# Small-node attention of a fused block: scores issued two units ahead, edge-table sum on VectorE, bias adds and key rounding moved

## The chip, the cores and the metric

One NeuronCore of one Trainium2 chip runs the whole program in one launch. The metric is the device time of one execution in microseconds (us). Engines: PE is TensorE's matmuls and PEld its weight loads, DVE is VectorE, ACT is ScalarE, POOL is GpSimd, SP is SyncE, which here only issues DMAs.

## The reference

A token mixer over a 56x56 image with 64 channels (batch 4) gives 3136 tokens, and 32 text tokens are put behind them, so `h` is 4 x 3168 x 64. Four residual layers follow; the change touches the first of them and the norm ahead of it:

```python
h = _L0_tok_ref(x, ...)                                  # image mixer
h = jnp.concatenate([h, txt], axis=1)
h = h + _L0_attn_ref(_layernorm(h, axis=-1), edge_index, Wq, bq, Wk, bk, Wv, bv, Wo, bo, gamma, beta)
h = h + _L0_ffn_ref(_layernorm(h, axis=-1), ...)         # 16 experts
h = h + _L1_attn_ref(_layernorm(h, axis=-1), Wq, Wk, Wv) # softmax over the query axis
h = h + _L1_ffn_ref(_layernorm(h, axis=-1), ...)         # 8 experts

def _L0_attn_ref(x, edge_index, ...):                    # 8 heads of 8
    scores = jnp.einsum('bnhd,bmhd->bhnm', q, k) * scale
    mask = jnp.zeros((n, n), bool).at[diag, diag].set(True)
    mask = mask.at[edge_index[0], edge_index[1]].set(True)   # 16384 edges, all between the first 512 nodes
    w = jax.nn.softmax(jnp.where(mask, scores, -jnp.inf), axis=-1)
    out = jnp.einsum('bhnm,bmhd->bnhd', w, v).reshape(b, n, D) @ Wo + bo
    return _layer_norm(out + x, gamma, beta)
```

A node of 512 or above has no edge but its own, so its attention is only its own value row times `Wo`. Only the first 512 tokens of each batch (TPC = 4 tiles of 128) need real attention with a 512 x 512 mask.

## The kernel before, in words

`build` writes one instruction stream per engine. The program has nine stages; `stage_end` drains an engine and makes it wait until all five have come to the same point. `H` and `Y` hold 4 x 25 tiles of 128 tokens by 64. Stage 2 is the image mixer. While it runs, GpSimd scatters the edges as ones into four DRAM tables (`cells_dram`, WAYS = 4, 512 x 512 each).

**Stage 3, the first norm.** DVE takes mean and variance of each batch (`norm0_vector`, L771 to L785), ACT the square roots (L802) and the normalised rows of batches 0 to 2 (`norm0_scalar`, L812, 25 tiles each), DVE those of batch 3 (L796, 25 instructions). ACT's square root for batch 3 stands in its stream after 62 of its 75 tiles. Beside them `norm0_gpsimd` loads the four edge tables through GpSimd's own DMA queue into two buffers (L819), sums them (L826, three adds of 128x2048), turns the sum into a bf16 mask of 0 or a large negative number (L829), and clears the diagonal (L832).

**Stage 4, the attention over near nodes** (`near_tensor`, `near_scalar`, `near_vector`, `near_gpsimd`) has two parts.

The *projections* go through 16 chunks, four for each batch: one of 4 tiles that is near, three that are far (8, 8 and 5 tiles). PE turns a chunk (L1409), ACT copies it out (`nXT`, L1549 to L1552), PE multiplies: for a near chunk queries and keys (L1424) and values (L1433), for a far one only values times `Wo` (L1433). DVE adds the far products onto `Y` (L1616) and writes the near values (L1611). After the chunk behind a near one ACT moves queries and keys out of PSUM with scale and bias (`project`, L1538, four tiles `qf`), and DVE (`combine`) rounds each of the four to fp32r (`qhi`, L1601) and forms the low part beside it (L1603); result `comb`. PE may start the products of chunk c once DVE has used chunk c-2 (`out_used`). GpSimd adds a bias to the near rows of a batch as soon as its chunk is turned (L1391), and another to the far rows once the four chunks of the batch are done (L1397), then beta to `H` (L1379).

The *units* follow: 64 of them (4 batches x 2 head sets x 2 head pairs x 4 query tiles). For unit u PE makes scores of two heads and adds the mask by a product with the identity (`scores`: L1454, L1457, into PSUM banks 2(u mod 2) and the next); DVE takes the maximum (L1624), ACT the exponentials (L1564, two instructions, `prob`); PE turns the probabilities (`turn_probs`, 8 transposes, L1466, into banks 4 and 5); ACT copies one half out (L1592), DVE the other (L1594). Every 8 units there is an attended sum (`attend`, L1477, in the three units after a set is whole), which ACT copies out (L1574) at offset 4; every 16 units the result of a batch is turned, divided (DVE L1636, L1640), turned again and multiplied by `Wo` (PE L1491, L1497, L1504; DVE L1647) at offsets 6 to 13. All engines work strictly in the order of their streams.

The lines that set the order of the units, on PE and on DVE:

```python
            scores(0)
            for u in range(NU0 + 16):
                if u + 1 < NU0:
                    scores(u + 1)
                if u < NU0:
                    turn_probs(u)
                ...
                if 1 <= u <= NU0:
                    copy_probs(e, u - 1, 1)     # DVE, behind its maximum of unit u
```

`scores(u)` waits for the exponentials of unit u-2, whose two banks it writes again.

Of the kernel before, what the change touches and what calls it, by code (L numbers as in the profile page):

```python
# [58 lines left out]
def build(nc, I, out):  # L59
# [42 lines left out]
    with ExitStack() as ctx:  # L102
        def sb(name, shape, dt=F32, stack=ctx):
            return stack.enter_context(nc.sbuf_tensor(name, shape, dt))

        def sem(name):
            return ctx.enter_context(nc.semaphore(name))
# [114 lines left out]
        cells_cleared = sem("cells_cleared")  # L222
        cells_set = [sem(f"cells_set{w}") for w in range(WAYS)]
        cells_added = sem("cells_added")
        cells_loaded = [sem(f"cells_loaded{w}") for w in range(2)]
        mask_thresholded = sem("mask_thresholded")
        heads_set = sem("heads_set")

# [523 lines left out]


        ctx_n = ExitStack()
        cells = [sb(f"edge_cells{w}", [P, TPC, BANK], F32, ctx_n) for w in range(2)]
        cell_sum = sb("edge_cell_sum", [P, TPC, BANK], F32, ctx_n)
        n_st = [sb(f"n0_stats{j}", [P, TPB, 6], F32, ctx_n) for j in range(2)]
        n_mom = [sb(f"n0_moments{j}", [P, 5, TPB], F32, ctx_n) for j in range(B)]
        ctx_n.close()
# [5 lines left out]
        def norm0_vector(e):  # L765
            ch = Chain(e, n_dve)

            def moments(b):
                st, m = n_st[b % 2], n_mom[b]
                for t in range(TPB):  # L770
                    a = e.bn_stats(st[:, t, :], H[:, b * TPB + t, :])  # L771
                ch.link(a)
                ch.mark(e.tensor_tensor(m[:, 0, :], st[:, :, 1], st[:, :, 4], ALU.add))
                ch.mark(e.tensor_tensor(m[:, 1, :], st[:, :, 1], st[:, :, 4], ALU.subtract))
                ch.link(e.tensor_tensor(m[:, 2, :], st[:, :, 2], st[:, :, 5], ALU.add))
                ch.link(e.scalar_tensor_tensor(out=m[:, 1, :], in0=m[:, 1, :], scalar=D / 4.0, in1=m[:, 1, :],
                                               op0=ALU.mult, op1=ALU.mult))
                ch.link(e.tensor_tensor(m[:, 2, :], m[:, 2, :], m[:, 1, :], ALU.add))
                e.tensor_scalar(m[:, 3, :], m[:, 2, :], 1.0 / D, LN_EPS, ALU.mult, ALU.add).then_inc(n_var, 1)

            def inverse(b):
                m = n_mom[b]
                e.wait_ge(n_std, b + 1)
                ch.link(e.reciprocal(m[:, 3, :], m[:, 3, :]))
                e.scalar_tensor_tensor(out=m[:, 4, :], in0=m[:, 0, :], scalar=-0.5, in1=m[:, 3, :],  # L785
                                       op0=ALU.mult, op1=ALU.mult).then_inc(n_set, 1)

            moments(0)
            for b in range(1, B):
                moments(b)  # L790
                inverse(b - 1)
            inverse(B - 1)
            e.wait_ge(n_set, B)
            b = B - 1
            for t in range(TPB):
                e.tensor_scalar(Y[:, b * TPB + t, :], H[:, b * TPB + t, :], n_mom[b][:, 3, t:t + 1], n_mom[b][:, 4, t:t + 1],  # L796
                                ALU.mult, ALU.add)
# [14 lines left out]
                    e.activation(Y[:, b * TPB + t, :], H[:, b * TPB + t, :], ACT.Identity, bias=n_mom[b][:, 4, t:t + 1],  # L812
                                 scale=n_mom[b][:, 3, t:t + 1])

        def norm0_gpsimd(e):
            for w in range(WAYS):
                if w >= 2:
                    e.wait_ge(cells_added, w - 1)
                e.dma_start(cells[w % 2][:, :, :], cells_dram[w][:, :].rearrange("(t p k) o -> p t (k o)", p=P, k=BANK)  # L819
                            ).then_inc(cells_loaded[w % 2], 16)  # L820
                if w >= 1:
                    e.wait_ge(cells_loaded[w % 2], (w // 2 + 1) * 16)
                    e.wait_ge(cells_loaded[0], 16)
                    if w >= 2:
                        e.wait_ge(cells_added, w - 1)
                    e.tensor_tensor(cell_sum[:, :, :], cells[w % 2][:, :, :], (cells[0] if w == 1 else cell_sum)[:, :, :], ALU.add  # L826
                                    ).then_inc(cells_added, 1)
            e.wait_ge(cells_added, WAYS - 1)
            e.tensor_scalar(mask0[:, :, :], cell_sum[:, :, :], 0.5, MASKED, ALU.is_lt, ALU.mult).then_inc(mask_thresholded, 1)  # L829
            for t in range(TPC):  # L830
                e.wait_ge(mask_thresholded, t + 1)
                e.affine_select(out=mask0[:, t, :], in_=mask0[:, t, :], compare_op=ALU.not_equal, fill=0.0,  # L832
                                base=t * P, pattern=[[-1, BANK]], channel_multiplier=1).then_inc(mask_thresholded, 1)
# [496 lines left out]
        for b in range(B):  # L1330
# [15 lines left out]
        ctx_p = ExitStack()  # L1346
        nXT = [sb(f"a0_XT{j}", [P, BANK], F32, ctx_p) for j in range(XR)]
        qf = [sb(f"a0_qf{j}", [P, BANK], F32, ctx_p) for j in range(2 * SETS)]
        qhi = [sb(f"a0_qhi{j}", [P, BANK], F32R, ctx_p) for j in range(2)]
        ctx_p.close()  # L1350
        probT = [[sb(f"a0_probT{j}_{i}", [P, TPC, BANK], F32, ctx_a) for i in range(2)] for j in range(PT)]
        ctx_a.close()
        UNITS0 = [(b, s, p, t) for b in range(B) for s in range(SETS) for p in range(HPS // 2) for t in range(TPC)]
        NU0 = len(UNITS0)
        UPS = NU0 // (B * SETS)
        g_names = ("vx_set turned xt_copied done out_ready out_used q_ready qf_set hi_set comb_set biased "
                   "s_ready max_ready exp_ready p_turned p_copied_a p_copied_v attended o_copied o_turned r_ready att_ready "
                   "att_turned att_copied w_ready w_added beta")
        mid_sems = [sem(f"mid_{j}") for j in range(30)]
# [20 lines left out]
            e.wait_ge(ln_beta, B)  # L1380

        def near_gpsimd(e):
            for b in range(B):
                e.memset(vx[b][:, :, :, :], 0.0).then_inc(G["vx_set"], 1)
                e.wait_ge(G["vx_set"], 2 * b + 1)
                e.memset(vx[b][:, :, :, DH:DH + 1], 1.0).then_inc(G["vx_set"], 1)

            for b in range(B):
                e.wait_ge(G["turned"], b * PER_BATCH + 1)
                near = Y[:, b * TPB:b * TPB + NEAR_T, :]  # L1390
                e.tensor_tensor(near, near, row_bias[:, 1, :].unsqueeze(1).broadcast_to([P, NEAR_T, D]), ALU.add  # L1391
                                ).then_inc(G["biased"], 1)
            for b in range(B):
                e.wait_ge(G["out_used"], (b + 1) * PER_BATCH)
                n = TPB - NEAR_T
                far_rows = Y[:, b * TPB + NEAR_T:(b + 1) * TPB, :]
                e.tensor_tensor(far_rows, far_rows, vo_bias[:, :].unsqueeze(1).broadcast_to([P, n, D]), ALU.add  # L1397
                                ).then_inc(G["beta"], 1)
            add_beta(e)

        def near_tensor(e):
# [104 lines left out]
                mm.then_inc(G["w_ready"], 1)  # L1506

            e.wait_ge(G["qf_set"], 2 * SETS * B)
            scores(0)
            for u in range(NU0 + 16):  # L1510
                if u + 1 < NU0:
                    scores(u + 1)
                if u < NU0:
                    turn_probs(u)
                for n, at in near_sides(u):
                    if at in (1, 2, 3):
                        for k in {1: (0,), 2: (1,), 3: (2, 3)}[at]:
                            attend(n - 1, k)
                    if n % SETS == 0:
                        b = n // SETS - 1  # L1520
                        if at == 6:
                            turn_out(b, 0)
                        elif at == 8:
                            turn_out(b, 1)
                        elif at == 10:
                            turn_att(b)
                        elif at == 12:
                            out_product(b)

        def near_scalar(e):  # L1530
            def project(b):
                w = chunk_pairs(b * PER_BATCH) * P
                e.wait_ge(G["q_ready"], b + 1)
                for m in range(2 * SETS):
                    q, s = divmod(m, SETS)
                    if b >= 1:
                        e.wait_ge(G["comb_set"], 2 * SETS * (b - 1) + m + 1)
                    e.activation(qf[m][:, :].rearrange("p (j h i) -> p h j i", h=2, i=P),  # L1538
                                 psum[:, 4 + 2 * q:6 + 2 * q, s * w:(s + 1) * w].rearrange("p h (j i) -> p h j i", i=P),
                                 ACT.Identity, bias=bqk[:, m:m + 1], scale=SCALE if q == 0 else 1.0).then_inc(G["qf_set"], 1)  # L1540

            for c in range(NCHUNK):
                n = CHUNKS[c][2]
# [52 lines left out]
        def near_vector(e):  # L1596
            def combine(b):
                for m in range(2 * SETS):
                    q = m // SETS
                    e.wait_ge(G["qf_set"], 2 * SETS * b + m + 1)  # L1600
                    e.tensor_copy(qhi[m % 2][:, :], qf[m][:, :]).then_inc(G["hi_set"], 1)  # L1601
                    e.wait_ge(G["hi_set"], 2 * SETS * b + m + 1)
                    e.scalar_tensor_tensor(out=comb[b][m][:, :], in0=qhi[m % 2][:, :].bitcast(F32), scalar=lo_neg[:, q:q + 1],  # L1603
                                           in1=qf[m][:, :], op0=ALU.mult, op1=ALU.add).then_inc(G["comb_set"], 1)

            for c in range(NCHUNK):
# [14 lines left out]
            for u in range(NU0 + 16):  # L1621
                if u < NU0:
                    e.wait_ge(G["s_ready"], u + 1)
                    e.tensor_reduce(nmax[:, 2 * u:2 * u + 2], psum[:, 2 * (u % 2):2 * (u % 2) + 2, :], X, ALU.max, negate=True  # L1624
                                    ).then_inc(G["max_ready"], 1)
                if 1 <= u <= NU0:
                    copy_probs(e, u - 1, 1)
                for n, at in near_sides(u):
                    if n % SETS:
                        continue  # L1630
# [624 lines left out]
        def _(e):  # L2255
            weights_sync(e)
            stage_end(e, 1)
            tok_sync(e)
            for stage in range(2, 7):
                stage_end(e, stage)  # L2260
            f0["c_sync"](e, None)
            for stage in range(7, 9):
# [22 lines left out]
        def _(e):  # L2285
# [1 line left out]
            stage_end(e, 1)  # L2287
            tok_gpsimd(e)
            stage_end(e, 2)
            norm0_gpsimd(e)  # L2290
            stage_end(e, 3)
            near_or_far(e, near_gpsimd, far_gpsimd)
            stage_end(e, 4)
# [99 lines left out]
```

## Time and profile before

| | us |
|---|---|
| median of 3 runs (range) | 1877.08 (1876.28 to 1879.4) |
| the profiled execution | 1876.31 |
| its span | 1874.5 |
| PE, DVE, ACT, POOL busy | 1511.9, 1270.4, 1090.9, 733.7 |

The span is what lies between the first and the last recorded instruction; the time of the execution is 1.8 us more. Busy shares are means over nine stages with different limits, so they say little about the two stages that the change touches.

### The profile page before, as it was taken

Reading aid. Unit: us, or ns where it says so; the run is one execution under the profiler, and the core shown is the slowest. Engines: PE = TensorE matmul, PEld = TensorE weight load, DVE = VectorE, ACT = ScalarE, POOL = GpSimd, SP = SyncE. Lnnn points to the kernel's source line nnn. Section 1 sums busy time; section 2 is a strip of 40 time slices with the busy share of each in tenths; the row PEclk is TensorE's granted clock in tenths of the full one; section 3 lists DMA queues with packets and bytes.
Section 4 is the critical chain, followed back from the end, with each engine's and each line's share of the span. In section 5 each row is a group of like instructions: output and inputs, shape, how many; then the busy total and the mean of one; then the engine's idle time right before and its main releaser. Section 6 shows DMA issues by size and latency. Waiting matters only on the chain. (4 is left out here: it accounts for less than half of the span.)

```text
span 1874.5 us, 24666 instructions
## 1 busy us (share of the span) xinstructions
PE 1511.9 (81%) x7976; PEld 661.7 (35%) x7976; DVE 1270.4 (68%) x2401; ACT 1090.9 (58%) x1903; POOL 733.7 (39%) x761
## 2 busy tenths in 40 slices
PE   1888862688870079999999968998999989699998
PEld 0665641544440023333333334333333233333333
DVE  3566675766659856777777755565666656678876
ACT  1665645466651146777778743554655546488884
POOL 3666745410004345655556620121212121255555
PEclk9999985899995589999999979898999999799999
DMA  9444011000000065555555500000000000156565
GB/s 229 86 73 73 1 45 45 0 1 1 1 1 1 0 146 130 131 126 132 129 123 136 137 1 1 1 1 1 1 1 1 1 1 1 23 121 146 111 147 117
DMA packets 91150, 113.54 MB, mean 61 GB/s; under 512 B 42808, under 2 KB 48656, under 8 KB 89744
## 3 DMA queue, kind: packets, MB, share of 16 engines
q1 hardware_dynamic: 82552, 102.94, 25.4%
q0 software_dynamic: 5184, 4.27, 0.8%
q10 hardware_dynamic: 3288, 4.80, 0.8%
q8 instruction: 61, 1.00, 0.2%
q14 instruction: 65, 0.53, 0.1%
HBM read 92.92 MB, written 8.78 MB: 54 GB/s over the span
## 5 line engine op out<-in xcount | busy, mean ns | idle before, releaser
L1307 POOL TENSOR_TENSOR f_total<-f_total,f_term 128x512 f32<-128x512 f32 (+1 forms) x286 | 360.1, 1259 | 290.2 <-DVE f_term L1279 275.1
L1132 ACT ACTIVATE f_hid<-bank,bias 128x1024 f32<-128x1024 f32 (+1 forms) x312 | 325.9, 1075 | 87.2 <-PE bank L981 85.4
L981 PE MATMUL bank<-f_XT,f_w 64*128 64x512 f32 (+1 forms) x1248 | 312.9, 613 | 13.9 <-ACT f_hid L1132 13.9
L2232 DVE TENSOR_REDUCE a_nm<-bank 128x1 f32<-128x1024 f32 (+5 forms) x204 | 206.1, 1023 | 141.6 <-PE bank L2058 76.2
L2145 ACT ACTIVATE a_prb<-bank,a_nm 128x1024 f32<-128x1024 f32 (+5 forms) x204 | 194.5, 955 | 172.0 <-DVE a_nm L2232 171.2
L993 PE MATMUL bank<-f_hid,f_w 128*64 128x512 f32 (+1 forms) x1248 | 293.5, 592 | 0.2 <-DVE f_term L1279 0.2
L1279 DVE SCALAR_TENSOR_TENSOR f_term<-bank,bias,f_wb 128x512 f32<-128x512 f32 (+1 forms) x286 | 205.7, 725 | 112.8 <-PE bank L993 99.3
L2058 PE MATMUL bank<-a_QT,a_KT 64*128 64x512 f32 (+4 forms) x848 | 211.5, 572 | 41.8 <-ACT a_prb L2145 39.7
L1996 POOL TENSOR_SCALAR a_vs<-Y,a_fc,a_tot 128x64 f32<-128x64 f32 x192 | 72.6, 393 | 324.9 <-DVE a_tot L2198 318.7
L2080 PE MATMUL bank<-a_prb,a_vs 128*64 128x512 f32 (+4 forms) x848 | 184.3, 542 | 0.9 <-POOL a_vs L1996 0.9
L524 POOL DMA_INDIRECT edge_cells_dram<-edge_one,edge_cell x128 | 142.9, 1116 | 63.4 <-issue 35.1
L981 PEld LDWEIGHTS bank<-f_XT,f_w 64*128 64x128 f32 x1248 | 104.5, 188 | 159.1 <-ACT f_hid L1132 78.5
L993 PEld LDWEIGHTS bank<-f_hid,f_w 128*64 128x64 f32 x1248 | 76.5, 137 | 197.1 <-issue 160.1
L2058 PEld LDWEIGHTS bank<-a_QT,a_KT 64*128 64x128 f32 x848 | 70.7, 191 | 162.5 <-ACT a_prb L2145 138.7
L1564 ACT ACTIVATE a_prob<-bank,a_nmax 128x512 f32<-128x512 f32 x128 | 80.9, 683 | 75.1 <-DVE a_nmax L1624 74.6
L1624 DVE TENSOR_REDUCE a_nmax<-bank 128x2 f32<-128x1024 f32 x64 | 78.4, 1225 | 42.9 <-PE bank L1457 42.4
L957 PE MATMUL bank<-ident,Y 128*128 128x128 f32 x100 | 18.8, 316 | 93.6 <-DVEq L174 83.7
L1466 PE MATMUL bank<-ident,a_prob 128*128 128x128 f32 x512 | 68.9, 279 | 29.2 <-ACT a_probT L1592 27.7
L605 ACT ACTIVATE h<-bank,bias 64x224 f32<-64x224 f32 x112 | 49.5, 442 | 73.4 <-PE bank L544 72.2
L2080 PEld LDWEIGHTS bank<-a_prb,a_vs 128*64 128x64 f32 x848 | 56.6, 138 | 98.0 <-issue 72.3
L615 ACT ACTIVATE gate<-bank,bias 128x448 f32<-128x448 f32 x140 | 79.4, 634 | 3.4 <-PE bank L560 2.3
L729 POOL TENSOR_TENSOR Y<-Y,stat 128x1600 f32<-128x1600 f32 x1 | 4.4, 4432 | 193.7 <-DVE stat L704 193.7
(281 smaller groups left out, 2328.9 us busy)
## 6 DMA issues: line engine op xcount, KB each, us to landing
f_wb<-f_gates_dram SPq DMA_DIRECT2D x156, 512.0 KB, 6.5
edge_cells_dram<-blank ACTq DMA_DIRECT2D x4, 1024.0 KB, 10.1
edge_cells<-edge_cells_dram POOLq DMA_DIRECT2D x4, 1024.0 KB, 6.0
img_row<-img_col SPq DMA_DIRECT2D x4, 841.0 KB, 11.8
img_col<-img_col SPq DMA_DIRECT2D x4, 840.8 KB, 8.0
img_row<-img_col SPq DMA_DIRECT2D x4, 826.5 KB, 15.2
img_col<-in_x_dram SPq DMA_DIRECT2D x4, 784.0 KB, 8.0
out_dram<-H SPq DMA_DIRECT2D x9, 256.0 KB, 10.3
```

What stands on the lines that cost most here:

```text
L524: e.indirect_dma_start(out=cells_dram[w][:, :], out_offset=bass.IndirectOffsetOnAxis(ap=edge_cell[:, j:j + 1], axis=0), in_=edge_one[:, :] ...
L615: e.activation(gate[k % NG][:, :], bank[2 + k % 4][:, 0:CT], ACT.Sigmoid, bias=bcol("tok_b2", g)).then_inc(t_gate, 1)
L981: mm = e.matmul(hidden_bank[n % 2][:, h, 0:w], w1[h * D:(h + 1) * D, x, :], XT[h * D:(h + 1) * D, s * BANK:s * BANK + w], start=True, stop ...
L993: mm = e.matmul(out_bank[n % YB][h * D:(h + 1) * D, 0:w], w2[:, x, :], hid[n % HR][:, h, 0:w], start=True, stop=True, skip_group_check=True)
L1132: e.activation(hid[n % HR][:, :, 0:w], hidden_bank[n % 2][:, :, 0:w], func, bias=bcol(name + "_b1", x)).then_inc(S["act_done"], 1)
L1279: e.scalar_tensor_tensor(out=dst[:, 0:w], in0=out_bank[n % YB][:, 0:w], scalar=bcol(name + "_b2", x), in1=wb[n // QUAD % WB_SLOTS][:, x % ...
L1307: e.tensor_tensor(total[s % 2][:, 0:w], total[s % 2][:, 0:w], term[k % TR][:, 0:w], ALU.add).then_inc(S["summed"], 1)
L1564: e.activation(prob[n % PR][:, :], bank[2 * (u % 2) + i][:, :], ACT.Exp, bias=nmax[:, n:n + 1]).then_inc(G["exp_ready"], 1)
L2058: mm = e.matmul(score_bank(u)[:, h, 0:ws[h]], KT[h * D:(h + 1) * D, t, :], QT[h * D:(h + 1) * D, c:c + ws[h]], start=True, stop=not diag, ...
L2080: mm = e.matmul(bank[4 + s][h * D:(h + 1) * D, 0:ws[h]], vs[u % VR][:, :], prb[u % R][:, h, 0:ws[h]], start=(j == 0), stop=(j == TPB - 1), ...
L2145: e.activation(p, src, ACT.Exp, bias=nm[t % RT][:, s:s + 1], accum_out=sm[t % RT][:, s:s + 1]).then_inc(Z["exp_ready"], 1)
L2232: e.tensor_reduce(nm[t % RT][:, s:s + 1], src, axes, ALU.max, negate=True).then_inc(Z["max_ready"], 1)
```

## The change

Four edits, and what goes with them:

- **Units.** PE issues `scores(0)` and `scores(1)` ahead of the loop and then `scores(u + 2)` before `turn_probs(u)`. DVE copies the probabilities of unit u-2, not u-1, behind the maximum of unit u. ACT's order stays.
- **Edge tables.** SP loads all four tables into four buffers in the norm stage (`norm0_sync`). DVE sums them in place and thresholds them in `norm0_vector`, between the inverse deviation of batch 3 and the normalised rows of batch 3. GpSimd has nothing in that stage any more; it clears the diagonal at the start of stage 4 (`diagonal_gpsimd`), and PE waits for it ahead of the first scores.
- **Bias adds.** GpSimd's adds to near and far rows wait until all 16 chunks are turned and used and all four `combine` are done.
- **Key rounding.** ACT rounds the two key tiles of a batch (`khi_set`) behind its four `project` instructions, and DVE rounds the two query tiles only. `qhi` has four tiles instead of two.

```diff
         def norm0_vector(e):
...
             inverse(B - 1)
+            total = cells[0][:, :, :]
+            for w in range(1, WAYS):
+                e.wait_ge(cells_loaded[w - 1], 16)
+                e.wait_ge(cells_loaded[w], 16)
+                if w >= 2:
+                    e.wait_ge(cells_added, w - 1)
+                e.tensor_tensor(total, total, cells[w][:, :, :], ALU.add).then_inc(cells_added, 1)
+            e.wait_ge(cells_added, WAYS - 1)
+            e.tensor_scalar(mask0[:, :, :], total, 0.5, MASKED, ALU.is_lt, ALU.mult).then_inc(mask_thresholded, 1)
             e.wait_ge(n_set, B)
...
-        def norm0_gpsimd(e):
+        def norm0_sync(e):
             for w in range(WAYS):
...
+                e.dma_start(cells[w][:, :, :], cells_dram[w][:, :].rearrange("(t p k) o -> p t (k o)", p=P, k=BANK)
+                            ).then_inc(cells_loaded[w], 16)
+
+        def diagonal_gpsimd(e):
             for t in range(TPC):
...
         def near_gpsimd(e):
+            diagonal_gpsimd(e)
...
+            e.wait_ge(G["turned"], NCHUNK)
+            e.wait_ge(G["out_used"], NCHUNK)
+            e.wait_ge(G["comb_set"], 2 * SETS * B)
             for b in range(B):
-                e.wait_ge(G["turned"], b * PER_BATCH + 1)
...
             for b in range(B):
-                e.wait_ge(G["out_used"], (b + 1) * PER_BATCH)
...
             e.wait_ge(G["qf_set"], 2 * SETS * B)
+            e.wait_ge(mask_thresholded, TPC + 1)
             scores(0)
+            scores(1)
             for u in range(NU0 + 16):
-                if u + 1 < NU0:
-                    scores(u + 1)
+                if u + 2 < NU0:
+                    scores(u + 2)
                 if u < NU0:
                     turn_probs(u)
...
                                  ACT.Identity, bias=bqk[:, m:m + 1], scale=SCALE if q == 0 else 1.0).then_inc(G["qf_set"], 1)
+                for m in range(SETS, 2 * SETS):
+                    e.wait_ge(G["qf_set"], 2 * SETS * b + m + 1)
+                    if b >= 1:
+                        e.wait_ge(G["comb_set"], 2 * SETS * (b - 1) + m + 1)
+                    e.activation(qhi[m][:, :], qf[m][:, :], ACT.Copy).then_inc(G["khi_set"], 1)
...
             def combine(b):
...
-                if 1 <= u <= NU0:
-                    copy_probs(e, u - 1, 1)
+                if 2 <= u <= NU0 + 1:
+                    copy_probs(e, u - 2, 1)
```

How the streams stand now. PE's stream, the first units (`a_k_0`, `a_q_0` are keys and queries of batch 0, `a_prob` the probabilities; L1454, L1457 and L1466 are L1455, L1458 and L1467 in the changed file). Before:

```order
L1454 MATMUL bank<-a_k_0,a_q_0 128x512 x2
L1457 MATMUL bank<-mask,ident_bf 128x512 x2
L1454 MATMUL bank<-a_k_0,a_q_0 128x512 x2
L1457 MATMUL bank<-mask,ident_bf 128x512 x2
L1466 MATMUL bank<-ident,a_prob 128x128 x8
L1454 MATMUL bank<-a_k_0,a_q_0 128x512 x2
L1457 MATMUL bank<-mask,ident_bf 128x512 x2
```

Now:

```order
L1455 MATMUL bank<-a_k_0,a_q_0 128x512 x2
L1458 MATMUL bank<-mask,ident_bf 128x512 x2
L1455 MATMUL bank<-a_k_0,a_q_0 128x512 x2
L1458 MATMUL bank<-mask,ident_bf 128x512 x2
L1455 MATMUL bank<-a_k_0,a_q_0 128x512 x2
L1458 MATMUL bank<-mask,ident_bf 128x512 x2
L1467 MATMUL bank<-ident,a_prob 128x128 x8
```

Three units' scores now stand ahead of the first transposes, where there were two, and so on through the loop.

ACT's stream at the projection of batch 0, before:

```order
L1552 ACTIVATE a_XT<-bank 128x512
L1538 ACTIVATE a_qf<-bank,a_bqk 128x2x2x128 x4
L1552 ACTIVATE a_XT<-bank 128x512
L1549 ACTIVATE a_XT<-bank 128x256
```

and now:

```order
L1560 ACTIVATE a_XT<-bank 128x512
L1541 ACTIVATE a_qf<-bank,a_bqk 128x2x2x128 x4
L1548 ACTIVATE a_qhi<-a_qf 128x512 x2
L1560 ACTIVATE a_XT<-bank 128x512
L1557 ACTIVATE a_XT<-bank 128x256
```

Two roundings stand between the projection and the copy of the next chunk.

DVE's stream at the end of the norm, now (L804 was L796, and nothing stood ahead of it but the reciprocal and L785):

```order
L783 RECIPROCAL n_moments<-n_moments 128x25
L784 SCALAR_TENSOR_TENSOR n_moments<-n_moments 128x25
L798 TENSOR_TENSOR edge_cells<-edge_cells 128x2048 x3
L800 TENSOR_SCALAR mask<-edge_cells 128x2048
L804 TENSOR_SCALAR Y<-H,n_moments 128x64 x25
```

The four table instructions stand ahead of the 25 rows of batch 3.

## Rows read from the trace of the kernel before

**Rows 1.** Stretches of projections and units: length, busy PE, PEld, DVE, ACT, POOL, clock, DMA, GB/s.

```profile
316.60:363.20 46.60, 32.39 (x220) 27.68 (x220) 32.72 (x48) 19.43 (x37) 17.14 (x16) 0.86 0.00 1
363.20:548.00 184.80, 157.73 (x1014) 84.33 (x1014) 120.98 (x139) 113.68 (x196) 17.01 (x5) 0.98 0.00 1
```

**Rows 2.** Timeline of the norm: start, duration, engine, line, [idle before, releaser].

```profile
297.90 0.31 DVE L784 RECIPROCAL n_moments<-n_moments 128x25 f32<-128x25 f32 x1 [10.46 <-ACT n_moments L802]
...
298.47 17.46 DVE L796 TENSOR_SCALAR Y<-H,n_moments 128x64 f32<-128x64 f32 x25
302.95 7.13 POOL L829 TENSOR_SCALAR mask<-edge_cell_sum 128x2048 bf16<-128x2048 f32 x1
310.15 2.83 POOL L832 TENSOR_SCALAR_AFFINE_SELECT mask<-mask 128x512 bf16<-128x512 bf16 x4
```

**Rows 3.** Timeline of DVE from 313.1 to 316 us.

```profile
312.95 2.98 DVE L796 TENSOR_SCALAR Y<-H,n_moments 128x64 f32<-128x64 f32 x13
```

**Rows 4.** Timeline of the projections, one undisturbed batch.

```profile
329.69 2.42 ACT L1538 ACTIVATE a_qf<-bank,a_bqk 128x512 f32<-128x512 f32 x4 [1.34 <-PE bank L1424]
...
332.84 1.06 PE L1433 MATMUL bank<-a_wvo_bd,a_XT 128*128 128x128 f32 x8
...
335.44 2.00 PE L1424 MATMUL bank<-a_XT,a_qk_rep 64*128 64x256 f32 x16
```

**Rows 5.** Timeline of the projections, the last batches.

```profile
343.52 6.63 POOL L1397 TENSOR_TENSOR Y<-Y,a_vo_bias 128x1344 f32<-128x1344 f32 x2
343.88 3.39 DVE L1603 SCALAR_TENSOR_TENSOR a_q<-a_qhi,a_lo_neg,a_qf 128x512 fp32r<-128x512 f32 x1
...
352.99 1.22 PE L1433 MATMUL bank<-a_wv_bd,a_XT 128*128 128x128 f32 x4 [7.10 <-DVE Y L1616]
...
363.24 0.50 PE L1454 MATMUL bank<-a_k,a_q 32*128 32x512 f32 x2 [4.23 <-DVE Y L1616]
```

**Rows 6.** Timeline of the units: one pair of plain ones.

```profile
409.76 1.06 PE L1466 MATMUL bank<-ident,a_prob 128*128 128x128 f32 x8 [1.35 <-ACT a_probT L1592]
410.75 0.50 PE L1454 MATMUL bank<-a_k,a_q 32*128 32x512 f32 x2
...
411.83 1.22 DVE L1624 TENSOR_REDUCE a_nmax<-bank 128x2 f32<-128x1024 f32 x1 [0.28 <-PE bank L1457]
...
412.60 0.50 PE L1454 MATMUL bank<-a_k,a_q 32*128 32x512 f32 x2
...
413.09 1.26 ACT L1564 ACTIVATE a_prob<-bank,a_nmax 128x512 f32<-128x512 f32 x2 [1.63 <-DVE a_nmax L1624]
413.67 1.23 DVE L1624 TENSOR_REDUCE a_nmax<-bank 128x2 f32<-128x1024 f32 x1
...
414.99 1.06 PE L1466 MATMUL bank<-ident,a_prob 128*128 128x128 f32 x8 [1.35 <-ACT a_probT L1592]
```

**Rows 7.** Timeline of the units: two copies of the attended sum, and the last exponentials.

```profile
424.19 0.60 ACT L1574 ACTIVATE a_oT<-bank 128x512 f32<-128x512 f32 x1 [0.30 <-PE bank L1477]
...
519.19 0.60 ACT L1574 ACTIVATE a_oT<-bank 128x512 f32<-128x512 f32 x1 [0.28 <-PE bank L1477]
...
550.36 1.26 ACT L1564 ACTIVATE a_prob<-bank,a_nmax 128x512 f32<-128x512 f32 x2 [1.19 <-DVE a_nmax L1624]
```

**Rows 8.** Groups by line: count, busy us, mean ns of one, idle before.

```profile
L1477 PE MATMUL bank<-a_probT,a_vx 128*32 128x512 f32 x256 | 32.0, 601 | 0.8 <-ACT a_probT L1592 0.8
...
L722 DVE TENSOR_TENSOR H<-H,Y 128x1600 f32<-128x1600 f32 x3 | 5.3, 1811 | 0.0
```

**Rows 9.** Single lines: duration ns min/median/max, first and last start us.

```profile
L1601 DVE CAST a_qhi<-a_qf x16: 414/420/3230, 325.1 to 360.8; 128x512 fp32r<-128x512 f32 x16
...
L1379 POOL TENSOR_TENSOR H<-H,gb x4: 3562/3566/3568, 366.0 to 376.6; 128x1600 f32<-128x1600 f32 x4
...
L1624 DVE TENSOR_REDUCE a_nmax<-bank x64: 1223/1225/1226, 364.5 to 549.1; 128x2 f32<-128x1024 f32 x64
```

**Rows 10.** DMA issues of SP: size of one, us from issue to landing.

```profile
img_row<-img_col SPq DMA_DIRECT2D x4, 841.0 KB, 11.8
```

More of the change, by code:

```diff
@@ L224, in build @@
         cells_added = sem("cells_added")
-        cells_loaded = [sem(f"cells_loaded{w}") for w in range(2)]
+        cells_loaded = [sem(f"cells_loaded{w}") for w in range(WAYS)]
         mask_thresholded = sem("mask_thresholded")
@@ L754, in build @@
         ctx_n = ExitStack()
-        cells = [sb(f"edge_cells{w}", [P, TPC, BANK], F32, ctx_n) for w in range(2)]
-        cell_sum = sb("edge_cell_sum", [P, TPC, BANK], F32, ctx_n)
+        cells = [sb(f"edge_cells{w}", [P, TPC, BANK], F32, ctx_n) for w in range(WAYS)]
         n_st = [sb(f"n0_stats{j}", [P, TPB, 6], F32, ctx_n) for j in range(2)]
@@ L813, in norm0_scalar @@
                                  scale=n_mom[b][:, 3, t:t + 1])
-        def norm0_gpsimd(e):
+        def norm0_sync(e):
             for w in range(WAYS):
[L817 to L829, printed above, removed]
+                e.dma_start(cells[w][:, :, :], cells_dram[w][:, :].rearrange("(t p k) o -> p t (k o)", p=P, k=BANK)
+                            ).then_inc(cells_loaded[w], 16)
+        def diagonal_gpsimd(e):
             for t in range(TPC):
@@ L1348, in build @@
         qf = [sb(f"a0_qf{j}", [P, BANK], F32, ctx_p) for j in range(2 * SETS)]
-        qhi = [sb(f"a0_qhi{j}", [P, BANK], F32R, ctx_p) for j in range(2)]
+        qhi = [sb(f"a0_qhi{j}", [P, BANK], F32R, ctx_p) for j in range(2 * SETS)]
         ctx_p.close()
@@ L1355, in build @@
         UPS = NU0 // (B * SETS)
-        g_names = ("vx_set turned xt_copied done out_ready out_used q_ready qf_set hi_set comb_set biased "
+        g_names = ("vx_set turned xt_copied done out_ready out_used q_ready qf_set hi_set khi_set comb_set biased "
                    "s_ready max_ready exp_ready p_turned p_copied_a p_copied_v attended o_copied o_turned r_ready att_ready "
@@ L1599, in combine @@
                     q = m // SETS
[L1600 to L1603, printed above, removed]
+                    if q == 0:
+                        e.wait_ge(G["qf_set"], 2 * SETS * b + m + 1)
+                        e.tensor_copy(qhi[m][:, :], qf[m][:, :]).then_inc(G["hi_set"], 1)
+                        e.wait_ge(G["hi_set"], SETS * b + m + 1)
+                    else:
+                        e.wait_ge(G["khi_set"], SETS * b + m - SETS + 1)
+                    e.scalar_tensor_tensor(out=comb[b][m][:, :], in0=qhi[m][:, :].bitcast(F32), scalar=lo_neg[:, q:q + 1],
                                            in1=qf[m][:, :], op0=ALU.mult, op1=ALU.add).then_inc(G["comb_set"], 1)
@@ L2258, in _ @@
             tok_sync(e)
-            for stage in range(2, 7):
+            stage_end(e, 2)
+            norm0_sync(e)
+            for stage in range(3, 7):
                 stage_end(e, stage)
@@ L2289, in _ @@
             stage_end(e, 2)
-            norm0_gpsimd(e)
             stage_end(e, 3)
```

## The prediction

> **What bounds the kernel now.** I looked first at the stretches between the barriers, since the change touches only two of nine stages: the norm (267.8 to 315.9), the projections (316.6 to 363.2) and the units (from 363.2). In the projections PE is busy 32.4 of 46.6 us at a clock of 0.86 of full speed, in the units 157.7 of 184.8 at 0.98 [rows 1]. Neither is filled, so each is set by waits between engines, and the timeline tells which.
>
> *Norm.* DVE ends the stage. It sits idle for 10.46 us until ACT's last square root, then normalises batch 3 in 17.46 us [rows 2]. These 25 instructions need far less: 13 of them take 2.98 us once GpSimd is silent [rows 3], 0.23 us each. The rest is waiting for the two-operation threshold (7.13 us) and the sum on GpSimd, which hold them off.
>
> *Projections.* In an undisturbed batch the circle is: queries and keys in PSUM, ACT's four `project` (2.42 us), its copy of the next chunk, PE's far products 3.15 us after `project` began, then the next queries and keys, done 4.60 us later (335.44 + 2.00 - 332.84). That is 7.75 us per batch [rows 4]. In the last batches GpSimd's far-row adds (6.63 us for two) hold DVE's `combine`: one instruction takes 3.39 us instead of about 0.75. PE then idles 7.10 us, and its next products take 1.22 us for four where 1.06 sufficed for eight. The first scores start at 363.24, after 4.23 us more of waiting for DVE [rows 5].
>
> *Units.* Two plain units take 414.99 - 409.76 = 5.23 us, 2.61 each, while PE spends only 412.60 - 410.75 = 1.85 on a unit and DVE 413.67 - 411.83 = 1.84 [rows 6]. The gap comes with the order: the transposes of unit u wait for ACT, and the scores of unit u+2 stand behind them. With its attended sums a set of eight units takes (519.19 - 424.19) / 4 = 23.75 us, a batch of 16 units 47.5, and the last exponentials end at 551.6, 188.4 us after the first scores [rows 5, 7].
>
> **Part by part: the norm.** DVE gets three adds of 128x2048. The nearest row has 1600 columns and 1.81 us [rows 8]; in proportion that is 2.3 us, and 7.0 with the waits between them. The threshold has one source. Scaled by four from the 128x512 cast of 0.42 us it costs 1.7; as slow as an add it costs 2.3; below 1.2 I see no row [rows 9]. I take 1.7, since the cast too has one SBUF source. Then 25 rows at 0.23 follow, 5.7 us. From 298.47 that makes 14.4 and the end 312.9, against 315.9: **3.0 us gained**. The Trainium skill (VectorE: DVE Perf Modes, The perf-mode tier table) gives 1227 ns for an fp32 `tensor_scalar` of 2048 columns in SBUF; by it the end would be 0.5 us sooner. The loads must be there by 298. Four of 1 MB on SP's queue: its nearest transfer, the second of three issued together, lands after 11.8 us, with 1.7 MB moved by then [rows 10], so 4.2 MB need at most 29 us from 268, until 297, and less if part of the 11.8 is paid once. If each took those 11.8 us alone, the last would land at 315: that is the far end. ACT's share of the stage does not change. The diagonal (2.83 us [rows 2]) moves ahead of GpSimd's memsets in stage 4 and is done before the first value chunk, which DVE writes 6.5 us into the stage; scores come 40 us later. It costs nothing.
>
> **The projections.** Two roundings on ACT enter the circle: 0.6 us each like `project`'s (2.42 / 4 [rows 4]), so 1.2 per batch, perhaps as low as 0.9 or as high as 1.6 with a wait for its own last result. What they took from DVE (2 x 0.42) was not on the circle. Cycle then 9.0 instead of 7.75, for three batches, against 8.45 in the third of them now (q and k at 321.9 and 345.9, so 24.0 for three; then 27.0): +3.0. After the last q and k: 3.15 + 1.2 to the third chunk's products, 2.1 more to the last chunk's end, and DVE's last add 1.1 later: 7.6, where the trace has 17.3 (345.9 to 363.24 [rows 5]), nearly all of it the lock on DVE and what followed. The bias adds no longer stand there: -9.7. Net **6.7 us gained** (bounds: 5.5 to 7.6). The adds now run beside the units, 30 us from their start: 4 near ones, 4 of 3.3 [rows 5], 4 of 3.57 for beta [rows 9]. Their first reader on DVE is the batch result of unit 29, 60 us in. Beside beta's adds (366.0 to 376.6) DVE's maxima keep their 1.225 us, all 64 of them [rows 9], since they read PSUM. So the cover holds.
>
> **The units.** With scores two ahead, the circle of the PSUM banks is: scores to maximum 1.08 (411.83 - 410.75), maximum 1.22 plus 0.04, exponentials 1.26, about 0.1 back to PE: 3.7 for two units, 1.85 each. PE's own 1.85 and DVE's 1.84 are no longer [rows 6]: three limits meet there. So a plain unit goes from 2.61 to **1.85**. Attended sums are 32.0 / 8 = 4.0 us of PE each [rows 8], and now add in full, because no gap is left to hide them. The 14 transposes and products of a batch's result cost 14 x 0.124 = 1.7 (eight in 0.99, [rows 6]). What is late next: DVE waits in order for them three times per batch (offsets 7, 9, 13). There the maximum of the next unit, now ready earlier, stands behind a division that waits for PE. PE reaches it after the next scores (0.88) and transposes (0.97) and the turning itself (0.6): the maximum starts about 1.5 us late, of which PE uses some; I take 1.2 each. A batch: 16 x 1.85 + 2 x 4.0 + 1.7 + 3.6 = 42.9, against 47.5. The whole: 64 x 1.85 = 118.4, seven sums 28.0, three batches 5.1 and 10.8, start and end 3.0: 165.3 up to the last exponentials, against 188.4. The tail stays, apart from DVE's copy which was never last. The trace's first units run on a slow clock after the idle PE; in the new run the gap of 7.10 us is gone, and this is in the difference. I allow 1.1 for handovers where three limits are equal: **22 us gained** (bounds: 10 if a unit stays at 2.2 and the sums are not hidden; 35 if no wait of DVE costs).
>
> **The sum.** 3.0 + 6.7 + 22 = 31.7. Against the profiled execution (1876.3, span 1874.5) that is 1844.6; its time is 0.8 below the median of the three runs, so I predict **1845 us**. Differences of 0.2% (3.7 us) are what a measurement of this kernel can tell from none.
>
> **The rivals.**
> - *Everything overlaps.* PE becomes the bound: 16 x 1.85 + 8.0 + 1.7 = 39.3 per batch, 11 us less in all: 1834. For it: all three limits equal 1.85 only in sum, and DVE has slack where PE does sums. Against: DVE's order is fixed. Chance 0.10.
> - *The lookahead yields half.* Equal limits in fixed order lock into a slower rhythm, as now a pair alternates; a plain unit at 2.2 gives 64 x 0.35 = 22 us less than the full 48, and the result about 1857. For it: transposes of the second half wait for DVE's copy, which now stands behind a further maximum. Chance 0.16.
> - *The tables come late.* Loads end at 315 instead of 288: add, threshold and rows end at 325, 12 us later than summed: 1857. Chance 0.05.
> - *GpSimd's adds hold DVE in the units.* If the 30 us of adds stall DVE as they did `combine`, nine adds of 3 us would cost up to 20 us: 1865. Against: [rows 9]. The Trainium skill (SBUF — State Buffer, Who interferes with whom) says that a DVE instruction with at most one SBUF input, outside the two-port modes, does not contend with GpSimd; by it this rival costs nothing, and rows 9 agree. Chance 0.02.
> - *The change does not do what it says:* scores are issued ahead but released no sooner, since `scores(u + 2)` waits for both exponentials of unit u: units stay at 2.61, and 1866 remains. Against: [rows 6], where PE has no work while ACT copies. Chance 0.03.
> - *Slower.* Putting `scores(u + 2)` ahead of `turn_probs(u)` keeps the transposes behind both exponentials; units stay at 2.61, and in-order waits that hid in gaps (ACT's copy of the sum, 8 times; DVE's three waits, 3 batches) cost up to 3 us each: 17 x 3 = 51, less the 9.7 gained in the two other parts, about 1918 at the worst. With nothing gained per unit it decides the sign from 9.7 / 17 = 0.6 us each. Chance 0.03, of which 0.01 ends within the 0.2%.
>
> The forecast itself (1838 to 1853): 0.61. The range 1834 to 1860 takes in the half-yield case and the late tables, and leaves out some 0.1 to 0.2. Faster by over 0.2%: 0.97, all other cases together; within: 0.01; slower: 0.02.
>
> **What would show each step.** Plain units 1.8 to 1.9 us apart; about 43 us for 16 units, with DVE idle before the divisions; first scores 39 to 41 us after the stage's start; no `combine` instruction over 1.2 us; no PE idle of 7 us; DVE's norm ending near 313 with rows at 0.23. Wrong if units come at 2.2 or more, if the adds wait for a DMA, or if a stage that was not edited moves.

## The result and the profile after

The changed kernel takes 1842.97 us (median of 4 runs, 1840.53 to 1845.4), the kernel before 1876.68 in 4 runs. The ratio is 0.9819, with an interval of 0.9803 to 0.9834: 1.8% faster, 33.7 us between the medians. The forecast was 1845. The profiled execution has 1842.4 us and a span of 1840.5, against 1874.5.

Where the 34.0 us of span went, stage by stage. The borders are first starts in the timelines: DVE's first statistics of the norm, PE's first turn of a chunk, PE's first scores, and the end of DVE's last add onto `Y`; "rest" is the span behind that end.

| us | norm | projections | units | rest |
|---|---|---|---|---|
| before | 48.8 | 46.6 | 200.6 | 1310.7 |
| changed | 45.6 | 39.0 | 177.0 | 1310.5 |
| difference | -3.2 | -7.6 | -23.6 | -0.1 |

The norm itself begins 0.5 us later (268.40 against 267.86 us), so of the 34.5 us in the table 34.0 are left in the span.

The stretches, in the columns of [rows 1]:

```profile
313.90:352.90 39.00, 31.07 (x220) 25.79 (x220) 22.43 (x40) 22.62 (x45) 6.57 (x13) 0.92 0.00 1
352.90:515.00 162.10, 151.86 (x1014) 87.58 (x1014) 116.25 (x139) 113.90 (x196) 28.88 (x12) 0.98 0.00 1
```

Both stretches of units hold the same 1014 matmuls, busy 151.9 us now and 157.7 in [rows 1], but the stretch is 162 us long instead of 185.

*The norm*, in the timeline of the changed kernel:

```profile
298.44 0.31 DVE L783 RECIPROCAL n_moments<-n_moments 128x25 f32<-128x25 f32 x1 [11.49 <-ACT n_moments L810]
...
298.89 4.71 DVE L798 TENSOR_TENSOR edge_cells<-edge_cells 128x2048 f32<-128x2048 f32 x2
304.10 2.29 DVE L798 TENSOR_TENSOR edge_cells<-edge_cells 128x2048 f32<-128x2048 f32 x1 [0.50 <-DVE edge_cells L798]
306.43 1.23 DVE L800 TENSOR_SCALAR mask<-edge_cells 128x2048 bf16<-128x2048 f32 x1
307.57 5.66 DVE L804 TENSOR_SCALAR Y<-H,n_moments 128x64 f32<-128x64 f32 x25
```

The 25 rows take 5.66 us where [rows 2] have 17.46. The four table instructions stand where that time was. And DVE still idles 11.49 us ahead of them.

*The projections*, the circle of one batch and the start of the units:

```profile
336.76 2.42 ACT L1541 ACTIVATE a_qf<-bank,a_bqk 128x512 f32<-128x512 f32 x4 [1.34 <-PE bank L1425]
...
339.06 1.16 ACT L1548 ACTIVATE a_qhi<-a_qf 128x512 fp32r<-128x512 f32 x2
...
340.76 1.16 PE L1434 MATMUL bank<-a_wvo_bd,a_XT 128*128 128x128 f32 x8 [1.75 <-ACT a_XT L1560]
...
343.46 2.00 PE L1425 MATMUL bank<-a_XT,a_qk_rep 64*128 64x256 f32 x16
...
345.51 2.42 ACT L1541 ACTIVATE a_qf<-bank,a_bqk 128x512 f32<-128x512 f32 x4 [1.34 <-PE bank L1425]
...
352.87 2.77 POOL L1393 TENSOR_TENSOR Y<-Y,row_bias 128x256 f32<-128x256 f32 x4 [31.93 <-DVE Y L1627]
352.98 0.50 PE L1455 MATMUL bank<-a_k,a_q 32*128 32x512 f32 x2 [1.50 <-DVE Y L1627]
```

A batch takes 345.51 - 336.76 = 8.75 us, against 7.75 [rows 4]. PE waits 1.75 us in each for the chunk copy that ACT makes behind the two roundings. From the last `project` to the first scores it is 7.5 us, where the kernel before needed 17.3. GpSimd starts its adds when DVE has finished.

*The units*, two plain ones:

```profile
370.65 1.04 PE L1467 MATMUL bank<-ident,a_prob 128*128 128x128 f32 x8
370.85 1.23 DVE L1635 TENSOR_REDUCE a_nmax<-bank 128x2 f32<-128x1024 f32 x1
...
371.62 0.50 PE L1455 MATMUL bank<-a_k,a_q 32*128 32x512 f32 x2
...
372.49 1.04 PE L1467 MATMUL bank<-ident,a_prob 128*128 128x128 f32 x8
372.69 1.23 DVE L1635 TENSOR_REDUCE a_nmax<-bank 128x2 f32<-128x1024 f32 x1
```

One every 1.84 us, with no idle time in brackets on PE or DVE, where [rows 6] have 2.61. The copies of the attended sum show what a set of eight costs with everything in it:

```profile
384.81 0.60 ACT L1582 ACTIVATE a_oT<-bank 128x512 f32<-128x512 f32 x1 [1.72 <-PE bank L1478]
403.49 0.60 ACT L1582 ACTIVATE a_oT<-bank 128x512 f32<-128x512 f32 x1 [1.72 <-PE bank L1478]
425.88 0.60 ACT L1582 ACTIVATE a_oT<-bank 128x512 f32<-128x512 f32 x1 [1.72 <-PE bank L1478]
446.07 0.60 ACT L1582 ACTIVATE a_oT<-bank 128x512 f32<-128x512 f32 x1 [1.72 <-PE bank L1478]
```

The first set, with no result of a batch in it, takes 18.68 us, the next two 22.39 and 20.19: 42.6 for a batch, where [rows 7] give 47.5. What stretches a set is the wait of DVE in its own order:

```profile
414.34 0.60 PE L1492 MATMUL bank<-ident,a_oT 128*128 128x128 f32 x4
...
414.98 0.26 DVE L1647 RECIPROCAL a_rsum<-bank 128x16 f32<-128x16 f32 x1 [1.41 <-PE bank L1492]
...
415.48 1.21 DVE L1635 TENSOR_REDUCE a_nmax<-bank 128x2 f32<-128x1024 f32 x1
...
416.73 1.27 ACT L1572 ACTIVATE a_prob<-bank,a_nmax 128x512 f32<-128x512 f32 x2 [1.97 <-DVE a_nmax L1635]
...
417.44 0.63 PE L1467 MATMUL bank<-ident,a_prob 128*128 128x128 f32 x4 [1.09 <-ACT a_prob L1572]
```

Read it downwards: the division waits 1.41 us for the turned result, the maximum waits behind the division, ACT 1.97 us for the maximum, and PE 1.09 us for ACT.

### The profile page after: what moved, and what is told of

Same layout as the page of the kernel before. It is cut to its first block and busy times, and to the rows that moved or that the text cites. A ratio compares the mean times of both kernels' runs of the same rounds, so it can differ in the third digit from the quotient of the medians.

```text
span 1840.5 us, 24673 instructions
## 1 busy us (share of the span) xinstructions
PE 1504.7 (82%) x7976; PEld 662.3 (36%) x7976; DVE 1253.7 (68%) x2397; ACT 1095.5 (60%) x1911; POOL 708.0 (38%) x753
## 5 line engine op out<-in xcount | busy, mean ns | idle before, releaser
L1572 ACT ACTIVATE a_prob<-bank,a_nmax 128x512 f32<-128x512 f32 x128 | 81.0, 685 | 24.4 <-DVE a_nmax L1635 22.8
L1467 PE MATMUL bank<-ident,a_prob 128*128 128x128 f32 x512 | 69.1, 276 | 10.5 <-ACT a_prob L1572 9.4
L559 PE MATMUL bank<-h_hi,WS 128*128 128x448 f32 x140 | 56.7, 405 | 22.7 <-ACT gate L615 19.8
```

Source lines behind the costliest of these rows:

```text
L1572: e.activation(prob[n % PR][:, :], bank[2 * (u % 2) + i][:, :], ACT.Exp, bias=nmax[:, n:n + 1]).then_inc(G["exp_ready"], 1)
```

## The experiments

My theory was the forecast's: three parts that add up, the units carrying most. The rivals questioned each part's cause. Ratios are to the kernel before, timed beside each run; the changed kernel was timed apart from them, so a distance of 3 us to its 1842.97 is no clear difference.

**The units alone.** On the kernel before, only:

```diff
             scores(0)
+            scores(1)
             for u in range(NU0 + 16):
-                if u + 1 < NU0:
-                    scores(u + 1)
+                if u + 2 < NU0:
+                    scores(u + 2)
...
-                if 1 <= u <= NU0:
-                    copy_probs(e, u - 1, 1)
+                if 2 <= u <= NU0 + 1:
+                    copy_probs(e, u - 2, 1)
```

> The kernel before with the two edits of the units alone: scores two ahead, DVE's copy two units behind. My theory (the four edits add up, and the units carry most of it): the units shrink by 22 to 24 us as in the changed kernel (from 200.6 to about 177 us from first scores to the last DVE add), norm and projections stay, total about 1853. Rival (the units gain only because the projections no longer leave PE on the slow clock): less than 15 us gained, about 1865.

Measured 1851.67 us, ratio 0.9871 (0.9856 to 0.9886), 24.4 us off the 1876.08 of before. The units take 177.9 us, 22.7 less, as the theory has it. What remains of the 24.4 lies where the edit does nothing: the projections take 45.4 us in this profiled execution, and the rest behind the attention 1308.3.

**The edge tables alone.** The changed kernel with the other three edits undone.

> The changed kernel with units, bias adds and key rounding put back, so that the edge tables alone differ from the kernel before. Theory: DVE's norm ends 3 us sooner, nothing else moves, 3 us gained, about 1873.5. Rival (the tables on DVE are free of the lock, but GpSimd's later diagonal and memsets delay the first value chunk): within 1 us of the kernel before.

Measured 1872.94 us, ratio 0.9985 (0.9974 to 0.9996). The norm takes 45.6 us as in the changed kernel, 3.2 less than before; projections take 45.7 and units 201.2. The theory holds: 3 us, and neither of the two stages behind it moves by more than 0.8. The rest behind the attention is 2.6 us shorter in this profiled execution (1308.1), which also occurs with edits that do not touch the norm.

**The bias adds released early,** everything else as changed:

```diff
-            e.wait_ge(G["turned"], NCHUNK)
-            e.wait_ge(G["out_used"], NCHUNK)
-            e.wait_ge(G["comb_set"], 2 * SETS * B)
             for b in range(B):
+                e.wait_ge(G["turned"], b * PER_BATCH + 1)
...
             for b in range(B):
+                e.wait_ge(G["out_used"], (b + 1) * PER_BATCH)
```

> The changed kernel with GpSimd's bias adds released as before. Theory: DVE's instructions with two SBUF inputs or a cast are held again for about 3.3 us each, PE idles about 7 us and its clock falls, projections 8 to 10 us longer, about 1851. Rival (the gain of the projections came from DVE's fewer roundings): less than 3 us lost.

Measured 1845.94 us, ratio 0.9834 (0.982 to 0.9847), 3 us behind the changed kernel, which alone would not be clear of the noise. The projections take 42.2 us, 3.2 more instead of the 8 to 10 that I expected. Both theory and rival miss: the lock (DVE held while GpSimd adds) is there, the idle of 7 us ahead of the last batch's products is not.

```profile
342.20 9.63 POOL L1397 TENSOR_TENSOR Y<-Y,a_vo_bias 128x1344 f32<-128x1344 f32 x3
342.71 1.07 DVE L1626 TENSOR_TENSOR Y<-Y,bank 128x512 f32<-128x512 f32 x2
...
347.37 1.58 DVE L1609 CAST a_qhi<-a_qf 128x512 fp32r<-128x512 f32 x1
...
348.99 3.40 DVE L1613 SCALAR_TENSOR_TENSOR a_q<-a_qhi,a_lo_neg,a_qf 128x512 fp32r<-128x512 f32 x1
...
356.18 0.80 PE L1454 MATMUL bank<-a_k,a_q 32*128 32x512 f32 x2 [5.42 <-DVE Y L1626]
```

GpSimd's adds start at 342.2, but DVE's `combine` of batch 2 is in its last instruction (the last two take 1.91 us instead of 1.41), and its next two read PSUM and are not held. Only the `combine` of batch 3 meets the lock, and behind it stands nothing but the end: PE waits 5.42 us ahead of the first scores, where the changed kernel has 1.50. With rounding on DVE (the run with the tables alone) the adds meet the `combine` of batch 2, and PE, whose products of batch 3 wait for DVE, idles as in [rows 5]:

```profile
340.16 3.40 DVE L1604 SCALAR_TENSOR_TENSOR a_q<-a_qhi,a_lo_neg,a_qf 128x512 fp32r<-128x512 f32 x1
343.49 3.23 DVE L1602 CAST a_qhi<-a_qf 128x512 fp32r<-128x512 f32 x1
```

```profile
349.29 1.22 PE L1433 MATMUL bank<-a_wv_bd,a_XT 128*128 128x128 f32 x4 [7.12 <-DVE Y L1617]
```

**The key rounding back on DVE,** everything else as changed; ACT loses the two instructions per batch, and DVE casts all four tiles.

> The changed kernel with the key rounding back on DVE. Theory: ACT's two roundings are on the circle of the projections and cost 1.0 us per batch there, DVE has room; three batches and the end give 3 to 4 us back: about 1839.5. Rival (DVE becomes the late engine with four roundings): no change, 1843.

Measured 1840.23 us, ratio 0.9809 (0.9796 to 0.9822), 2.7 us ahead of the changed kernel's median, which is near what can be told. The trace tells it better. The circle is back at 7.71 us, 1.04 less for each batch:

```profile
334.66 2.42 ACT L1541 ACTIVATE a_qf<-bank,a_bqk 128x512 f32<-128x512 f32 x4 [1.34 <-PE bank L1425]
...
342.37 2.42 ACT L1541 ACTIVATE a_qf<-bank,a_bqk 128x512 f32<-128x512 f32 x4 [1.34 <-PE bank L1425]
```

```profile
351.38 0.79 PE L1455 MATMUL bank<-a_k,a_q 32*128 32x512 f32 x2 [4.08 <-DVE Y L1619]
```

But the end costs more: PE waits 4.08 us for DVE's last `combine` and adds, not 1.50, so from the last `project` to the first scores it is 9.0 us instead of 7.5. Three circles give 3.1 back, the end takes 1.5, the first `project` comes 0.4 sooner after the start of the stage, and the projections are 37.0 us long, 2.0 less.

The two edits of the projections therefore do not add. From these four kernels, with the rest of each irrelevant for this stage:

| projections, us | adds released early | adds held |
|---|---|---|
| rounding on DVE | 45.7 | 37.0 |
| rounding on ACT | 42.2 | 39.0 |

Holding the adds is worth 8.7 us with the rounding on DVE and 3.2 with it on ACT. Moving the rounding gains 3.5 where the adds are free to collide, and loses 2.0 once they are held. Kernels with the same projections differ too: 45.4 to 46.6 us over three of them in the upper left cell, 37.0 and 37.2 in the upper right, 38.1 to 39.0 over five in the lower right. Part of that is the way from the stage's start to the first `project`, 4.5 to 5.3 us. Counted from the first `project`, the four kernels of the table have 41.2 and 32.1, 37.6 and 33.7, so holding is worth 9.1 or 3.9, and moving the rounding +3.6 or -1.6.

**DVE's copy one unit behind again,** PE's order as changed.

```diff
-                if 2 <= u <= NU0 + 1:
-                    copy_probs(e, u - 2, 1)
+                if 1 <= u <= NU0:
+                    copy_probs(e, u - 1, 1)
```

> The changed kernel with DVE's copy one unit behind again, scores still two ahead. Theory: a maximum stands behind a copy that waits for PE, PE's transposes stand behind scores that wait for ACT; plain units alternate 3.4 and 1.85, 2.6 on average as before, so nearly all of the units' gain is lost: 17 to 18 us slower than the changed kernel, about 1860. Rival (the PE order alone brings the gain): within 3 us of 1843.

Measured 1856.92 us, ratio 0.9896 (0.9881 to 0.9911). That is 14 us slower than the changed kernel, where I expected 17 to 18. The units take 192.0 us: 15.0 of the 23.6 are lost. Plain units come in pairs again:

```profile
372.12 1.26 ACT L1572 ACTIVATE a_prob<-bank,a_nmax 128x512 f32<-128x512 f32 x2 [1.08 <-DVE a_nmax L1635]
...
374.41 1.27 ACT L1572 ACTIVATE a_prob<-bank,a_nmax 128x512 f32<-128x512 f32 x2 [0.54 <-DVE a_nmax L1635]
...
377.25 1.26 ACT L1572 ACTIVATE a_prob<-bank,a_nmax 128x512 f32<-128x512 f32 x2 [1.08 <-DVE a_nmax L1635]
```

It is 5.13 us for two, as expected on average, but the pair is 2.29 and 2.84 us, not 1.85 and 3.4. The order on PE alone brings a third of the gain, and little of it in plain units, which were at 2.61: most lies in the units around the attended sums, as a batch of 16 takes 45.3 us instead of 47.5.

**Scores one ahead again,** DVE's copy two units behind.

> The changed kernel with scores one ahead again, DVE's copy still two units behind. Theory: transposes wait for a copy that stands behind a maximum whose scores stand behind the transposes of the unit before, so each unit is a full round, about 3.5 us: 64 units and the sums about 266 instead of 177 us, so about 1930, slower than the kernel before. Rival (lag of the copy does no harm): as the kernel before in the units, about 1866.

Measured 1970.11 us, ratio 1.05 (1.0476 to 1.0525): slower than the kernel before, as expected, but the units take 297.3 us where I expected 266.

```profile
379.06 1.27 ACT L1571 ACTIVATE a_prob<-bank,a_nmax 128x512 f32<-128x512 f32 x2 [3.03 <-DVE a_nmax L1634]
...
383.84 1.27 ACT L1571 ACTIVATE a_prob<-bank,a_nmax 128x512 f32<-128x512 f32 x2 [3.03 <-DVE a_nmax L1634]
...
387.45 0.69 ACT L1571 ACTIVATE a_prob<-bank,a_nmax 128x512 f32<-128x512 f32 x1 [1.86 <-DVE a_nmax L1634]
```

```profile
352.90:650.00 297.10, 201.62 (x1080) 105.68 (x1080) 122.51 (x148) 118.17 (x204) 28.70 (x12) 0.84 0.00 1
379.06:383.84 4.78, 3.62 (x12) 2.02 (x12) 1.82 (x3) 1.75 (x4) 2.54 (x1) 0.56 0.00 0
383.84:387.45 3.61, 2.04 (x12) 1.22 (x12) 1.82 (x3) 1.75 (x4) 0.00 (x0) 1.00 0.00 0
```

A unit is 4.78 us long here and 3.61 the next time. The second value is near the full round of 3.5 that I had worked out; the first is the same round of 12 matmuls with PE mostly at its slower clock (1.2 instead of 2.4 GHz), at a grant of 0.56 where the next round has 1.00. Over the units the grant is 0.84, against 0.98 in the changed kernel. That part I had not priced. An estimate from these rows: a mean of 0.84 is 95 of 297 us at the slower clock, 20 rounds of 4.78, each 1.17 us too long, so 23 of the 31 us above my expectation.

**The tables in DVE's idle time,** everything else as changed: the three adds and the threshold stand ahead of `inverse(B - 1)` instead of behind it.

> The changed kernel with the three adds and the threshold ahead of the last inverse deviation, where DVE idles 11.5 us. Theory: the tables have landed by 283 us, DVE fills the hole, its norm ends 8.3 us sooner: about 1834.5. Rival (the landing is late, or ACT's end at 302.7 plus the barrier sets the stage): 4 us or less gained.

Measured 1831.66 us, ratio 0.9764 (0.9748 to 0.978), 11.3 below the changed kernel's median. The norm takes 37.0 us, 8.6 less; the rest behind the attention happens to be 2.3 us shorter in this profiled execution, as in others (1308 to 1314 over all profiled executions), so I do not count it for the edit.

```profile
286.46 7.13 DVE L797 TENSOR_TENSOR edge_cells<-edge_cells 128x2048 f32<-128x2048 f32 x3
293.63 1.23 DVE L799 TENSOR_SCALAR mask<-edge_cells 128x2048 bf16<-128x2048 f32 x1
...
298.05 0.31 DVE L783 RECIPROCAL n_moments<-n_moments 128x25 f32<-128x25 f32 x1 [3.19 <-ACT n_moments L810]
...
298.62 5.66 DVE L804 TENSOR_SCALAR Y<-H,n_moments 128x64 f32<-128x64 f32 x25
```

The loads, issued at 267.9 to 269.5, landed within 12.2 us, so the tables are there by 286.5, and all four instructions fit in.

**The divisions one unit later,** everything else as changed:

```diff
-                    if at in (7, 9):
-                        half = (at - 7) // 2
+                    if at in (8, 10):
+                        half = (at - 8) // 2
...
-                    if at == 13:
+                    if at == 14:
```

> The changed kernel with DVE's two divisions and its last add of a batch one unit later (offsets 8, 10, 14). Theory: these three in-order waits hold a maximum that is ready and cost 1.2 us each net of PE's work, three per batch, three batches; without them a batch of 16 units takes 39.5 instead of 42.6 us and the whole 10 to 11 us less: about 1832.5. Rival (PE's attended sums and its order set the 42.6): 2 us or less gained.

Measured 1831.88 us, ratio 0.9767 (0.9751 to 0.9784). The units take 165.9 us, 11.1 less, 1.2 for each of the nine waits. The division now waits for nobody:

```profile
409.44 0.61 PE L1458 MATMUL bank<-mask,ident_bf 128*128 128x512 bf16 x2
409.55 0.25 DVE L1647 RECIPROCAL a_rsum<-bank 128x16 f32<-128x16 f32 x1
...
410.09 1.23 DVE L1635 TENSOR_REDUCE a_nmax<-bank 128x2 f32<-128x1024 f32 x1
```

**The three together:** tables in the idle time, rounding on DVE, divisions later.

> The changed kernel with the three single edits that helped: tables in DVE's idle time, key rounding back on DVE, divisions one unit later. Theory (they sit in three different parts and do not meet): norm 9 us shorter, projections 2 us, units 11 us, about 1821. Rival (once the units give up their waits or DVE takes the rounding, another limit eats a part): above 1826.

Measured 1821.23 us, ratio 0.9701 (0.9686 to 0.9716): 21.7 us below the changed kernel. Norm 37.0, projections 37.2, units 165.7 us, which is 8.6, 1.8 and 11.3 less than in the changed kernel. Stage by stage the parts add up.

## Why the prediction was right, and where it was not

- **The norm** (3.0 forecast, 3.2 measured). The adds took 2.29 us each, the rows 5.66 in all, as worked out. The threshold took 1.23, not the 1.7 that I had scaled from the cast: the figure of the Trainium skill (VectorE: DVE Perf Modes, The perf-mode tier table), 1227 ns, was the right one, and the trace has just that. By luck it was offset by 0.50 us of idle ahead of the third add, whose cause the trace does not show. The loads landed within 12.4 us of their issue at 268.3 to 269.9; their rival is out.
- **The projections** (6.7 forecast, 7.6 measured, at the edge of my bounds). Two terms were mis-sized: the two roundings cost 1.0 us per batch, not 1.2 to 1.25, and the end took 7.5, not 7.6. The step that failed is one the sum did not need: I took the 9.7 us at the end as the adds' own, and the rounding on DVE as off the circle and worth nothing. The end is 17.3 us with neither edit, 11.4 with the rounding moved alone, 9.0 with the adds held alone, 7.5 with both. So holding the adds shortens it by 8.3 or by 3.9, by what stands beside it. With the rounding moved, `combine` is shorter and the circle longer, so that DVE is all but through with batch 2 when GpSimd's far-row adds begin; and even with the adds held the shorter `combine` is worth 1.5 at the end. I had priced the rounding as a loss; where the adds are free it is a gain of 3.5.
- **The units** (22 forecast, 23.6 measured). A plain unit at 1.85 was 1.84, a batch at 42.9 was 42.6, the last exponentials ended 164.9 us after the first scores, where the terms gave 165.3. The further 1.1 allowed for handovers was not used. The price of DVE's waits, 1.2 each, was shown by taking them away. The statement on the clock was wrong: I wrote that the slow first units were due to the 7 us gap and would go with it. That gap did go, and the first units are slow all the same:

```profile
352.90:356.00 3.10, 2.37 (x8) 0.62 (x8) 1.84 (x2) 0.69 (x2) 3.10 (x5) 0.76 0.00 0
356.00:358.00 2.00, 1.37 (x4) 0.65 (x5) 0.61 (x1) 1.84 (x4) 2.00 (x1) 0.50 0.00 0
358.00:360.00 2.00, 2.00 (x9) 1.51 (x7) 1.23 (x1) 0.72 (x2) 2.00 (x2) 0.50 0.00 0
360.00:362.00 2.00, 2.00 (x11) 1.18 (x11) 1.04 (x2) 1.04 (x2) 2.00 (x2) 0.67 0.00 0
```

  The clock is at half in the second and third stretch (columns as in [rows 1]). It fell at about 354.5 us (0.98 from 354.0 to 354.5, 0.50 from 354.5 to 355.0), with PE at work, after idle times of 1.75 us ahead of 349.51 and 1.50 us ahead of 352.98. It is at full again some 8 us after the first scores (1.00 from 361.5 on), and the kernel before needed about 8 us too (1.00 from 371 on). So the saving that I meant is hardly in the 23.6, and the units alone, on the kernel before with its 7 us gap, gained 22.7 as well.
- **The rivals.** Full overlap needed DVE's waits to cost nothing, and they cost 11. A slower rhythm exists, but it needs DVE's copy one unit behind, and it is 2.57 us for a unit and not 2.2. (The price of that rival does not follow from its terms either: 22 us less than the forecast is 1867. Its 1857 takes for granted that 10 us of sums and waits hide in the longer units.) GpSimd's adds beside the units hold nobody: all 64 copies of DVE last 0.680 to 0.692 us, and the first adds lie beside them. The slower rival had the right kind of cause, two orders that do not fit, in the wrong pair: it is scores one ahead with the copy two behind that ends slower than before, by 5%.

## What to carry to other kernels

Lookahead in a ring of engines that work in order is a property of all their orders together: scores two ahead without the later copy kept a third of the gain, the later copy without the scores cost 5%. Once such a loop is tight, look for every in-order wait that used to hide in its gaps, and move it by one unit; three offsets gave 11 us here. Two edits on one stage may not add: test the two by two table before crediting either, and put moved work into an idle time that the trace already shows, not behind it.

## What the runs showed of the hardware that I had not expected

In the changed kernel the granted clock fell to half 1.5 us into the units, although PE had been busy in between and neither of its two idle times after 345 us was longer than 1.75 us. And in the run with scores one ahead a PE that worked 201.6 of 297.1 us was granted 0.84 of full speed on average, so that equal rounds took 3.61 or 4.78 us: that loop pays for its idle time twice. Not every loop with idle rounds does. The kernel before left PE idle in every pair of units, busy 157.7 of 184.8 us, and was granted 0.98.
